# The additions of a pair's squares: all seven on VectorE

## The diff under test

The five additions of each pair that GpSimd did are done by VectorE at places between its other operations, those of the first pair in the score stage's last chunk. One semaphore, fd, now counts all seven additions and both folds, nine per pair; the waits for it are renumbered. The operations and their sizes stay the same.

```diff
--- before.py
+++ after.py
@@ -210,8 +210,7 @@
         G_ld = [sem(f"gelu_loaded{i}") for i in range(2)]
         gmix = sem("gelu_blocks_summed")
         sq = sem("squares")
-        ac = sem("squares_summed")
-        fd = sem("squares_folded")
+        fd = sem("squares_summed_and_folded")
         l2 = sem("square_sums")
         q1, q2, q3, q4, q5, q6, q7 = [sem(f"value_product{i}") for i in range(1, 8)]
         d1, d5, du, d21 = [sem(n) for n in ("value1_copied", "value5_copied", "value16_copied", "value21_copied")]
@@ -349,11 +348,14 @@
             return e.tensor_scalar(out=st[0:n, 16:17], in0=st[0:n, 12:13], scalar1=st[0:n, 15:16],
                                    scalar2=-1.0, op0=ALU.mult, op1=ALU.mult)
 
+
+        FD = 9
+
         def add_squares(e, q, i):
             e.wait_ge(sq, 8 * q + i + 1)
             if i > 1:
-                e.wait_ge(ac, 5 * q + i - 1)
-            e.tensor_tensor(out=acc, in0=acc, in1=sqb[i % 2], op=ALU.add).then_inc(ac, 1)
+                e.wait_ge(fd, FD * q + i - 1)
+            e.tensor_tensor(out=acc, in0=acc, in1=sqb[i % 2], op=ALU.add).then_inc(fd, 1)
 
         def a_pool(e):
             def scalars(q):
@@ -406,11 +408,6 @@
                     item(c + 1, i)
             for j in range(KP):
                 load_v(j)
-                if j == 5:
-                    add_squares(e, 0, 1)
-                if j in (7, 9):
-                    add_squares(e, 0, j - 5)
-                    add_squares(e, 0, j - 4)
 
         def a_tensor(e):
             e.wait_ge(s_const, 2)
@@ -717,6 +714,8 @@
                     else:
                         if k == 6:
                             gelu_blocks(e, 0)
+                        for i in {2: (1,), 3: (2, 3), 4: (4, 5)}.get(k, ()):
+                            add_squares(e, 0, i)
                         for j in (2 * k - 4, 2 * k - 3):
                             if j >= 0:
                                 v_blocks(e, j)
@@ -747,13 +746,13 @@
             x = Gp[q % 2][:, 4 * i:4 * i + 4, :].rearrange("p k w -> p (k w)")
             if i == 0:
                 if q > 0:
-                    e.wait_ge(fd, 4 * q)
+                    e.wait_ge(fd, FD * q)
                 e.activation(out=acc, in_=x, func=AF.Square).then_inc(sq, 1)
             else:
                 if i >= 3:
-                    e.wait_ge(ac, 5 * q + i - 2)
+                    e.wait_ge(fd, FD * q + i - 2)
                 elif q > 0:
-                    e.wait_ge(fd, 4 * q - 1 - i)
+                    e.wait_ge(fd, FD * q - 1 - i)
                 e.activation(out=sqb[i % 2], in_=x, func=AF.Square).then_inc(sq, 1)
 
         def gelu_blocks(e, q, part=None):
@@ -866,9 +865,6 @@
             for q in range(NP):
                 if 2 <= q < 14:
                     cast_weight(q - 2)
-                if q + 1 < NP:
-                    for i in range(1, 6):
-                        add_squares(e, q + 1, i)
                 if q == HALO_END + 2:
                     halo_scalars()
                 if q == HALO_END + 4:
@@ -940,7 +936,7 @@
                 e.wait_ge(d5, q + 1)
                 product(q, mid, sc(2), B22, False).then_inc(q3, 1)
                 e.wait_ge(s_const, 3)
-                e.wait_ge(fd, 4 * (q + 1))
+                e.wait_ge(fd, FD * (q + 1))
                 if q > 0:
                     e.wait_ge(v2, 2 * q)
                 else:
@@ -1089,19 +1085,11 @@
                 e.scalar_tensor_tensor(out=xr[t % 4], in0=y, scalar=st2[t % 2][:, 15:16],
                                        in1=xr[t % 4], op0=ALU.mult, op1=ALU.add).then_inc(x1, 1)
 
-            def add_last(q, i):
-                e.wait_ge(sq, 8 * q + i + 1)
-                if i == 6:
-                    e.wait_ge(ac, 5 * (q + 1))
-                else:
-                    e.wait_ge(fd, 4 * q + 1)
-                e.tensor_tensor(out=acc, in0=acc, in1=sqb[i % 2], op=ALU.add).then_inc(fd, 1)
-
             def fold_squares(q):
-                e.wait_ge(fd, 4 * q + 2)
+                e.wait_ge(fd, FD * q + 7)
                 e.tensor_tensor(out=acc[:, 0:512], in0=acc[:, 0:512], in1=acc[:, 512:1024], op=ALU.add
                                 ).then_inc(fd, 1)
-                e.wait_ge(fd, 4 * q + 3)
+                e.wait_ge(fd, FD * q + 8)
                 if q > 0:
                     e.wait_ge(l2, q)
                 e.tensor_tensor(out=acc2, in0=acc[:, 0:256], in1=acc[:, 256:512], op=ALU.add
@@ -1163,10 +1151,10 @@
                     attn_stats(2 * q - 1)
                     attn_scalars(2 * q - 1)
                     x1_scalars(2 * q - 2)
-                add_last(q, 6)
+                add_squares(e, q, 6)
                 if q > 0:
                     gelu_blocks(e, q, 1)
-                add_last(q, 7)
+                add_squares(e, q, 7)
                 if q > 0:
                     attn_rows(2 * q - 1)
                 fold_squares(q)
@@ -1190,7 +1178,9 @@
                                 ).then_inc(t12, 1)
                 if q + 1 < NP:
                     attn_stats(2 * q)
+                    add_squares(e, q + 1, 1)
                     attn_scalars(2 * q)
+                    add_squares(e, q + 1, 2)
                 else:
                     b_first(e, 1)
                 e.wait_ge(q7, q + 1)
@@ -1200,9 +1190,13 @@
                 if q + 1 == NP:
                     attn_stats(2 * q)
                     attn_scalars(2 * q)
+                if q + 1 < NP:
+                    add_squares(e, q + 1, 3)
                 attn_rows(2 * q)
                 if q + 1 < NP:
+                    add_squares(e, q + 1, 4)
                     gelu_blocks(e, q + 1, 2)
+                    add_squares(e, q + 1, 5)
                 else:
                     b_first(e, 2)
                 if q in (HALO_END + 3, HALO_END + 4):
@@ -1278,7 +1272,7 @@
             if part == 0:
                 e.wait_ge(b_L[0], 64)
                 e.wait_ge(s_mu, 48)
-                e.wait_ge(fd, 4 * NP)
+                e.wait_ge(fd, FD * NP)
                 for q in range(8):
                     b_difference(e, 0, q)
             elif part == 1:
```

## What the kernel has to compute

```python
x = x + layernorm(attn(layernorm(x), K, V))
x = x + layernorm(ffn(layernorm(x), W_r, W_k, W_v, mu_r, mu_k))

def attn(h, K, V):                     # h: (4, 8192, 1024), K and V: (4096, 1024)
    g = gelu(h @ K.T)                  # (4, 8192, 4096)
    l2 = norm(g, axis=-1)              # root of the sum of 4096 squares
    return (g / l2 * sqrt(4096)) @ V
```

## Where the time went without the edit

| what | value |
|---|---|
| time, median of 3 runs | 1234.3 us (1233.99 to 1234.83) |
| time of the profiled execution | 1236.14 us |
| its span, slowest core (cores: 1224.4 to 1235.1) | 1235.1 us |
| TensorE busy | 1149.7 us (93%) |
| VectorE busy | 842.3 us (68%) |
| ScalarE busy | 722.2 us (58%) |
| GpSimd busy | 417.4 us (34%) |
| GpSimd additions of squares (line 356), 80 of 2717 ns | 217.3 us |
| starts of the load of Gp that stand in the chain of waits, one for every second pair | 526.89, 579.83, 632.60, 685.42 us |
| one pair, 672.0 to 698.5 us: TensorE, VectorE, ScalarE, GpSimd busy | 25.85, 20.81, 17.91, 14.36 us |
| TensorE idle before line 884 for ScalarE's copy of line 1026, 480 to 840 us | 16.2 us in 12 times |

### One profiled run, no edit

The page is one execution under the profiler, slowest core; times in us unless marked ns, Lnnn a source line. Parts: engine busy times, 40 slices in busy tenths (PEclk is TensorE's granted clock), DMA queues, the critical chain, the costliest instruction groups (busy, mean ns, idle before and its releaser), DMA issues.

```text
span 1235.1 us, 20819 instructions; the slowest of 8 cores (1224.4 to 1235.1 us)
## 1 busy us (share of the span) xinstructions
PE 1149.7 (93%) x5683; PEld 561.3 (45%) x5762; DVE 842.3 (68%) x1425; ACT 722.2 (58%) x1187; POOL 417.4 (34%) x269
## 2 busy tenths in 40 slices
PE   3889999999999989999999999889769999999997
PEld 2333555666655534444444444434334444444443
DVE  6766664736545767777877787887658667766735
ACT  5545777777767726666676666657425434543452
POOL 4335160614403305555446565444001210121111
PEclk9999999999999999999999999999889999999998
DMA  9997474654549994667776667757566344624231
GB/s 216 192 209 172 146 177 152 150 163 127 139 142 189 189 233 145 189 178 211 206 215 198 186 180 211 213 173 205 188 147 172 112 112 121 172 103 113 94 137 68
DMA packets 194339, 205.22 MB, mean 166 GB/s; under 512 B 66098, under 2 KB 164402, under 8 KB 193268
## 3 DMA queue, kind: packets, MB, share of 16 engines
q1 hardware_dynamic: 155044, 147.00, 42.0%
q0 software_dynamic: 17280, 23.07, 12.7%
q10 hardware_dynamic: 21904, 33.82, 8.1%
HBM read 136.39 MB, written 81.82 MB: 177 GB/s over the span
## 4 chain that ended last, share of the span: by engine, by line
PE 62%; DMA 9%; DVE 9%; issue 7%; POOL 6%; ACT 3%; SPq 2%; ACTq 1%; DVEq 0%; POOLq 0%
PE ps L431 28%; PE ps L884 10%; PE ps L1394 8%; PE ps L1362 8%; PE ps L1376 8%; POOL acc L356 5%; DMA Gp<-gd 4%; DMA xa<-xin 2%; DMA Vc<-vv 1%; DMA xf<-xin 1%; SPq L1250 1%; DVE st L598 1%; DVE xr L1273 1%; DMA L<-ln2d 1%; DVE acc L1098 1%
## 5 line engine op out<-in xcount | busy, mean ns | idle before, releaser
L356 POOL TENSOR_TENSOR acc<-acc,sq 128x1024 f32<-128x1024 f32 x80 | 217.3, 2717 | 201.6 <-ACT sq L757 192.9
L431 PE MATMUL ps<-lnA,Kc 128*128 128x384 bf16 (+1 forms) x1334 | 248.3, 347 | 15.4 <-ACT tp L547 8.9
L884 PE MATMUL ps<-Vc,Gp 128*128 128x512 bf16 x1001 | 226.2, 380 | 5.3 <-DMA Vc<-vv 2.5
L344 POOL TENSOR_TENSOR st<-st,mhalf 128x1 f32<-128x1 f32 (+1 forms) x65 | 57.6, 887 | 480.0 <-DVE st L1457 315.2
L884 PE MATMUL ps<-Vc,Sc 128*128 128x512 bf16 x752 | 174.9, 383 | 19.1 <-ACT yR L1026 17.9
L431 PEld LDWEIGHTS ps<-lnA,Kc 128*128 128x128 bf16 x1344 | 131.3, 98 | 130.7 <-issue 25.0
L884 PEld LDWEIGHTS ps<-Vc,Gp 128*128 128x128 bf16 x1024 | 100.3, 99 | 122.6 <-issue 6.9
L757 ACT ACTIVATE sq<-Gp 128x1024 f32<-128x1024 bf16 x112 | 117.0, 1051 | 61.0 <-POOL acc L356 61.0
L431 PE MATMUL ps<-lnB,Kc 128*128 128x385 bf16 (+1 forms) x896 | 146.3, 326 | 0.0
L693 DVE TENSOR_TENSOR tu<-ps,tu 128x384 f32<-128x384 f32 (+2 forms) x80 | 46.3, 584 | 125.8 <-PE ps L431 121.2
L1394 PE MATMUL ps<-Wv_sb,kact 128*128 128x512 bf16 x502 | 117.4, 385 | 9.8 <-DVE yb L1453 9.4
(11 more groups left out here) (135 smaller groups left out, 1468.8 us busy)
## 6 DMA issues: line engine op xcount, KB each, us to landing
Gp<-gd SPq DMA_DIRECT2D x16, 2048.0 KB, 13.2
gd<-gst ACTq DMA_DIRECT2D x64, 384.0 KB, 3.5
xres<-xin SPq DMA_DIRECT2D x32, 512.0 KB, 4.3
x1d<-xres SPq DMA_DIRECT2D x32, 512.0 KB, 6.4
x1b<-x1d SPq DMA_DIRECT2D x32, 512.0 KB, 4.4
out<-ob SPq DMA_DIRECT2D x31, 512.0 KB, 2.9
xa<-xin SPq DMA_DIRECT2D x28, 512.0 KB, 8.9
Kc<-kT POOLq DMA_DIRECT2D x16, 512.0 KB, 27.5
```

The source lines that it names most:

```text
L344: k = pl.up(e.tensor_tensor(out=st[0:n, 15:16], in0=st[0:n, 14:15], in1=mhalf[0:n, :], op=ALU.pow))
L356: e.tensor_tensor(out=acc, in0=acc, in1=sqb[i % 2], op=ALU.add).then_inc(ac, 1)
L431: m = e.matmul(o[:, 0:n], kblock(s, j, d), x[:, d * w:d * w + n], start=(first and d == 0), stop=(d == 3), skip_group_check=True)
L884: m = e.matmul(o, a(j), vspan(s, j), start=(first and j == 0), stop=(j == KP - 1), skip_group_check=True)
```

## Expected

The prediction took TensorE as nearly the bound, with a VectorE, ScalarE and load loop of little slack beside it. 1.7 us for each of 15 pairs (25 us) plus perhaps 1 us took 1234.3 to about 1260 us, range 1247 to 1273.

## On the chip

Slower: a run takes 4.6% more time than it did.

The kernel with the change takes 1290.46 us (median of 4 runs, 1288.33 to 1291.76); the kernel before took 1234.14 us in the same comparison. The ratio is 1.0456 (95% interval 1.0438 to 1.0474): 56.3 us slower.

The account below looks back on a forecast made before the run.

Parts of the forecast that it names:

- VectorE's net load grows by 2.4 us per pair, to about 23.2 us, and throughput would hold: Value stage: VectorE takes on 6.1 us of additions per pair, gets 3.7 back, so 23.2 of 26.4 us; throughput holds.
- The first addition delays the fourth square, the root, the scalars and the sum for the right half (yR): Value stage: scalars near 681.5 instead of 679.4, yR near 683.3 instead of 680.05; TensorE's last product about 1.7 us late.
- its way to the other side: Value stage: slow operations and loads recover, absorbing the delay; TensorE loses 0.8 us wait per pair: 1224 us; faster: 0.06.
- This closes a loop with the 13.6 us load of the next gelu values, 1.2 to 2.1 us per pair, 25 us in all: Value stage: late product delays next Gp load, then sums and scalars; loop 28.2 against 26.4 us; likeliest 1.7 us per pair.
- In the score stage perhaps 1 us: Score stage: VectorE now waits for the first squares, perhaps 1 us in all.

## Looking back

### Why the prediction was wrong

The prediction said 1260 us (1247 to 1273) from 1234; the change gave 1290.5 us. The direction was right, the size and its main cause were not. That the kernel became slower by so much owes little to the argument, and the forecast of the direction was partly lucky: without the burst described next, the changed kernel is slower by 1.7% or by 0.6% only, depending on when the weight casts go.

**The main cause was not in it.** Besides the additions GpSimd issues twelve DMA casts of the weights (f32 to bf16, from DRAM to DRAM), one in each of twelve pairs, each placed in its program behind that pair's five additions. Nothing but those additions held the casts back. With the additions gone, GpSimd issued ten of them at about 440 us, just behind SyncE's issue of the load of the second pair's gelu values. That load (2 MB) then took 67.5 us instead of 22.3, TensorE stood still for it for 38.2 us, and the stretch from the issue of that load to the issue of the next grew from 35.7 to 84.5 us: 48.8 us of the 56.3. In the kernel before, with its additions untouched, issuing the casts in such a burst alone cost 50.6 us (1291.6 against 1241.0). With the change and one wait that let each cast go only after the fifth addition of its pair, the stretch was 39.1 us and the kernel took 1262.9 us. The prediction counted what GpSimd's additions cost and what waited for their results, and never asked what stood behind them in GpSimd's own order.

**VectorE's net load grows by 2.4 us per pair, to about 23.2 us, and throughput would hold: right.** VectorE was busy for 222.7 of the 260 us from 540 to 800 us, 23.0 us for a pair of 26.9. The two operations that ran while GpSimd added went back to normal: the block sum from 3.37 to 1.22 us, the residual line from 2.85 to 1.28. They give back 3.7 us of the 6.1 us of new additions. It was GpSimd's additions that had slowed them, not the casts: in the kernel before with all casts issued early, so that none ran beside the pairs, they still took 3.37 and 2.81 us on average. The Trainium skill's page "SBUF — State Buffer" says in the section "SBUF: two separate sides" that VectorE and GpSimd share a port pair, which one of them holds for a whole instruction when the VectorE operation has two SBUF inputs and the GpSimd operation reads SBUF. Both operations here have two such inputs, and the trace agrees, with 3.37 against 1.22 us for the same block sum.

**The first addition delays the fourth square, the root, the scalars and the sum for the right half (yR): right in kind, too large.** The sum of yR was predicted to end 8.7 us after the start of TensorE's products on the gelu values; it ended after 7.6 us (5.4 before); 0.8 of the 1.1 us too many lie ahead of the addition, which began after 2.7 us and not after 3.5. TensorE waited for it ten times between 540 and 800 us, 8.8 us in all, where before it had waited once, for 0.4 us. But the 8.3 us that it had waited there in nine times for a copy by ScalarE fell to 0.3 us. The sum of the prediction did not take off this old wait; it stood only in its way to the other side.

**This closes a loop with the 13.6 us load of the next gelu values, 1.2 to 2.1 us per pair, 25 us in all: mis-sized, for the measured kernel.** It lost only 0.3 us per pair (26.5 to 26.9), 4.5 us in 13 pairs. The length of the load was carried over from the kernel before, where a cast ran beside it. In the kernel after there were no casts left in the steady pairs, and the load took 10.0 us. Two runs separate this. With the change and paced casts the loads took 13.0 us and a pair 27.7 us, 1.2 more than before, at the lower edge of the predicted 1.2 to 2.1; VectorE's first block sum waited for the load, 10.0 us in 260; that kernel took 1262.9 us, 21.9 above its own before, of which the 13 pairs can account for some 15 us (359.6 against 344.7 us, in traces from two chips). With the casts also kept off the loads, these took 10.2 us, a pair 26.8 us, the block sum waited 0.3 us, and the kernel took 1247.9 us, 6.9 above. So the predicted loop exists, but only while casts and loads meet, and the burst, at a far higher price, had switched it off.

**In the score stage perhaps 1 us: near.** 1.4 us in the measured kernel by the medians of the cores. With the casts paced, moving only the first pair's additions back to GpSimd ended the stage 3.0 us earlier in the mean of the cores, on a second chip; the single cores overlap, and the time stayed at 1262.8 us.

**One reading of the chain of waits misled.** The chain of the kernel before named the gelu load in every second pair, and I took it as binding there. But in 260 us of that kernel VectorE's first block sum had waited for the load for only 0.6 us, and when the burst took the casts off it in the kernel with its additions untouched, the load fell from 13.1 to 10.1 us and a pair stayed at 26.5 us. That the load stood on the chain did not mean that a shorter one would end the kernel sooner; only the additions on VectorE made its length count.

### What to carry to other kernels

Before you take work off an engine, list everything that follows it in that engine's program, DMA issues above all: an instruction that waits for nothing itself starts when its predecessors let it, and they may be its only brake. Give background transfers their own wait, tied to the stage they are meant for, and one that ends only when the load that the critical path needs has landed: here the second wait brought 1262.9 us down to 1247.9. A duration taken from the old trace holds only as long as its neighbours stay; when a change moves them, look up the same transfer in a stretch without them (here the last load of the kernel before, with no cast beside it, took 9.8 us). And before you call a transfer on the chain of waits binding, look up how long anything waited for it.

### What the runs showed of the hardware

- A burst of 512 KB DRAM-to-DRAM casts on one queue starves a 2 MB load on another. Queues (packets, MB, share of the 16 engines' time) while both had work and the loads of V, which share the casts' queue q0, had landed; first the changed kernel, 460 to 500 us, then the kernel before with the casts in a burst, 470 to 510 us:
```profile
q0 software_dynamic: 266, 4.19, 92.1%
q1 hardware_dynamic: 360, 0.18, 2.0%
```
```profile
q0 software_dynamic: 258, 4.19, 94.5%
q1 hardware_dynamic: 259, 0.13, 1.7%
```
In packets the two queues were near to even, 258 against 259 in the second stretch; in bytes they were not, as a packet of the casts holds about 16 KB and one of the load 0.5 KB. Worked out (share times 40 us times 16 engines, by packets), a packet of the casts took 2.2 to 2.3 us of an engine and one of the load 0.04 us. The Trainium skill's page "DMA: Bandwidth & Descriptors", section "Queues, rings and completion order", says that each DMA engine goes round the queues that have work and drains a whole packet of one before it switches. The counts of the second stretch agree with that, if the profile's packets are the page's; those of the first are 360 to 266, and no run here varied the packet size.
- One cast beside a 2 MB load costs both, with the additions on VectorE in either case: 13.0 us for the load against 10.2 when they were kept apart, 8.9 against 7.3 us for a cast of Wr.
- The standstill also cost clock. Windows of the kernel after (us, busy of PE, PEld, DVE, ACT, POOL, then the granted clock, the DMA share and GB/s):
```profile
460.00:470.00 10.00, 8.45 (x41) 3.88 (x40) 0.69 (x2) 0.59 (x1) 0.00 (x0) 1.00 0.92 110
...
480.00:490.00 10.00, 0.00 (x0) 0.00 (x0) 0.00 (x0) 0.00 (x0) 0.00 (x0) 0.50 0.92 105
...
500.00:510.00 10.00, 3.39 (x9) 1.19 (x10) 2.95 (x3) 2.95 (x3) 0.00 (x0) 0.50 0.93 288
510.00:520.00 10.00, 4.18 (x13) 1.41 (x12) 6.74 (x12) 5.14 (x6) 0.00 (x0) 0.67 0.08 34
```
TensorE was granted full speed (2.4 GHz) while it was fed, half (1.2 GHz) within the standstill, and was still at half when the matmuls came back: the 16 from 506.6 us on took 6.30 us, where the 16 at 464.8 us took 3.61, so 2.7 us more.
